# Linear attention with a gated FFN: the last batch's output projection in one fp32 matmul a chunk, half of its z products on GpSimd, and a new order of the instructions

### What does this kernel compute?

```python
# attention, on layernorm(x); 16 heads of 64
q = elu(x @ Wq) + 1;  k = elu(x @ Wk) + 1;  v = x @ Wv;  g = sigmoid(x @ Wg + bg)
kv    = einsum('bhnd,bhne->bhde', k, v)
z     = 1 / clip(einsum('bhnd,bhd->bhn', q, k.sum(-2)), 1e-6)
out   = einsum('bhnd,bhde->bhne', q * 64**-0.5, kv) * z[..., None] * g
attn  = out.reshape(b, n, 1024) @ Wo
x1    = x + layernorm(attn)
# FFN, on y = layernorm(x1), y_prev = y of the token before
xr = mu_r * y + (1 - mu_r) * y_prev;  xk = mu_k * y + (1 - mu_k) * y_prev
ffn   = sigmoid(xr @ W_r.T) * (relu(xk @ W_k.T) ** 2 @ W_v.T)
out   = x1 + layernorm(ffn)
```

### What does the change do?

For the last batch alone, the output projection drops the split: one fp32 matmul a chunk, with the weights `wo_f` (centred by `centre_wo`, not rounded) and with the gated chunk `o` as it is. `round_o` and `rest_o` of the last batch are gone. `wo_f` gets a buffer of its own; it lay in the last two chunks of `th`. The odd chunks' product with z moves from VectorE to GpSimd. Beside that, the lists of all engines are in another order, at the start, in the loop and at the end.

```diff
-        wo_f = th[:, NC - 2:NC, :].rearrange("p s n -> p (s n)")
+        wo_f = sb("wo_f", [P, HD])[:, :]
...
+            def end_project_out(c):
+                if c == 0:
+                    pe.wait_ge(x1_ready, NT * (B - 1))
+                    pe.wait_ge(wo_cent, 2)
+                if c % 2:
+                    pe.wait_ge(last["o"], c // 2 + 1)
+                else:
+                    pe.wait_ge(o_ready, NC * (B - 1) + c // 2 + 1)
+                pe.matmul(dbank[:, :], wo_f[:, P * c:P * c + P], o[:, c, :],
+                          start=c == 0, stop=c == NC - 1).then_inc(o_used, 1)
...
@@ TensorE, final()
                 project_g(B - 1, 1, 5)
+                project_g(B - 1, 1, 6)
                 numerators(B - 1, 0, ybank[2:4])
                 numerators(B - 1, 1, abank)
-                project_g(B - 1, 1, 6)
                 project_g(B - 1, 1, 7)
+                end_project_out(0)
                 tail_x2(B - 2)
                 numerators(B - 1, 2, ybank[2:4])
                 numerators(B - 1, 3, abank)
-                project_out(B - 1, 0)
+                end_project_out(1)
+                end_project_out(2)
                 tail_k(B - 2)
-                project_out(B - 1, 1)
-                project_out(B - 1, 2)
+                end_project_out(3)
                 tail_r(B - 2)
+                end_project_out(4)
                 tail_v(B - 2)
-                project_out(B - 1, 3)
-                project_out(B - 1, 4)
-                project_out(B - 1, 5)
-                project_out(B - 1, 6)
-                project_out(B - 1, 7)
+                end_project_out(5)
+                end_project_out(6)
+                end_project_out(7)
...
@@ ScalarE, final(): the eight round_o(B - 1, c) are gone, e.g.
-                round_o(B - 1, 0)
-                round_o(B - 1, 1)
...
@@ VectorE, final()
+                gate_z(B - 1, 0)
                 gate_numerator(B - 1, 2, abank)
                 gate_numerator(B - 1, 3, abank)
-                gate_z(B - 1, 0)
-                gate_z(B - 1, 1)
                 gate_z(B - 1, 2)
-                gate_z(B - 1, 3)
+                gate_numerator(B - 1, 4, ybank[2:4])
                 shift_k(B - 2)
                 shift_r(B - 2)
-                gate_numerator(B - 1, 4, ybank[2:4])
+                gate_numerator(B - 1, 5, ybank[2:4])
+                gate_numerator(B - 1, 6, abank)
+                gate_numerator(B - 1, 7, abank)
                 gate_z(B - 1, 4)
-                gate_numerator(B - 1, 5, ybank[2:4])
-                gate_z(B - 1, 5)
-                gate_numerator(B - 1, 6, abank)
                 gate_z(B - 1, 6)
-                gate_numerator(B - 1, 7, abank)
-                gate_z(B - 1, 7)
...
@@ GpSimd
+            def end_gate_z(c):
+                pool.wait_ge(gn_ready, NC * (B - 1) + c + 1)
+                pool.wait_ge(z_in[c // 2], 32 * B)
+                pool.tensor_tensor(o[:, c, :], th[:, c, :], z[:, c, :], ALU.mult).then_inc(last["o"], 1)
...
-                rest_o(B - 1, 0)
...
-                rest_o(B - 1, 7)
+                end_gate_z(1)
+                end_gate_z(3)
+                end_gate_z(5)
+                end_gate_z(7)
...
@@ TensorE, body(): one of the places where the order alone changes
-                project_out(b - 1, 1)
-                project_q(b, par, 4)
                 if two:
                     tail_r(b - 2)
+                project_out(b - 1, 1)
+                project_q(b, par, 5)
                 ktv(b, 0)
                 ktv(b, 1)
                 project_out(b - 1, 2)
+                project_q(b, par, 6)
+                project_q(b, par, 7)
                 project_out(b - 1, 3)
+                project_out(b - 1, 4)
                 if two:
                     tail_v(b - 2)
-                project_q(b, par, 5)
-                project_q(b, par, 6)
-                project_out(b - 1, 4)
                 project_out(b - 1, 5)
-                project_q(b, par, 7)
```

More of the change, by code:

```diff
@@ L536, in first @@
                 warm_start()
+                transpose_x0(0)
+                transpose_x0(1)
                 centre("k", 0)
-                transpose_x0(1)
-                transpose_x0(0)
                 centre("k", 1)
@@ L551, in first @@
                 project_k(0, 0, 6)
+                add_ktx(0, 0)
+                add_ktx(0, 1)
                 project_k(0, 0, 7)
-                add_ktx(0, 0)
                 centre("v", 0)
-                add_ktx(0, 1)
                 add_ktx(0, 2)
                 add_ktx(0, 3)
-                centre("v", 1)
                 project_q(0, 0, 0)
                 project_q(0, 0, 1)
+                centre("v", 1)
+                project_q(0, 0, 2)
+                project_q(0, 0, 3)
                 add_ktx(0, 4)
                 add_ktx(0, 5)
-                project_q(0, 0, 2)
-                project_q(0, 0, 3)
+                project_q(0, 0, 4)
                 add_ktx(0, 6)
-                project_q(0, 0, 4)
                 project_q(0, 0, 5)
-                transpose_wm()
                 add_ktx(0, 7)
                 project_q(0, 0, 6)
+                transpose_wm()
                 project_q(0, 0, 7)
@@ L579, in body @@
             def body(b, par, two):
+                transpose_x(b)
                 project_g(b - 1, 1 - par, 3)
@@ L607, in body @@
                 add_ktx(b, 5)
-                add_ktx(b, 6)
                 project_q(b, par, 2)
                 project_q(b, par, 3)
+                add_ktx(b, 6)
                 add_ktx(b, 7)
@@ L638, in final @@
             def final():
+                transpose_x(B - 1)
                 project_g(B - 2, 0, 3)
                 project_g(B - 2, 0, 4)
-                transpose_x(B - 1)
                 project_g(B - 2, 0, 5)
@@ L653, in final @@
                 numerators(B - 2, 3, (dbank, sbank), other=True)
+                add_ktx(B - 1, 0)
                 project_k(B - 1, 1, 5)
-                add_ktx(B - 1, 0)
                 tail_x2(B - 3)
+                project_k(B - 1, 1, 6)
                 add_ktx(B - 1, 1)
-                project_k(B - 1, 1, 6)
                 project_k(B - 1, 1, 7)
@@ L669, in final @@
                 add_ktx(B - 1, 5)
+                tail_r(B - 3)
                 project_q(B - 1, 1, 3)
                 project_q(B - 1, 1, 4)
-                tail_r(B - 3)
                 add_ktx(B - 1, 6)
-                add_ktx(B - 1, 7)
                 project_q(B - 1, 1, 5)
@@ L678, in final @@
                 project_out(B - 2, 3)
+                project_q(B - 1, 1, 6)
                 project_out(B - 2, 4)
-                project_q(B - 1, 1, 6)
+                add_ktx(B - 1, 7)
                 project_q(B - 1, 1, 7)
@@ L719, in final @@
                 end_k(1)
+                end_v(0)
                 end_r(0)
-                end_v(0)
                 end_r(1)
@@ L925, in first @@
                 zero_g()
+                split_xt0(1)
+                split_x(0)
+                split_xt0(0)
                 round_w("k", 0)
                 round_w("k", 1)
-                split_xt0(1)
-                split_xt0(0)
                 round_w("q", 0)
                 round_w("q", 1)
-                split_x(0)
                 exp_k(0, 0)
@@ L938, in first @@
                 round_k(0, 1)
+                round_w("g", 0)
                 round_k(0, 2)
                 round_k(0, 3)
-                round_w("g", 0)
                 exp_k(0, 4)
+                round_w("g", 1)
                 exp_k(0, 5)
-                round_w("g", 1)
                 exp_k(0, 6)
+                round_k(0, 4)
                 exp_k(0, 7)
+                round_k(0, 5)
                 round_w("v", 0)
-                round_k(0, 4)
-                round_k(0, 5)
-                round_w("v", 1)
                 exp_q(0, 0)
@@ L957, in first @@
                 exp_q(0, 4)
+                round_w("v", 1)
                 exp_q(0, 5)
@@ L967, in first @@
                 round_wo()
+                take_wm()
             def body(b, par, two):
+                split_x(b)
                 tanh_g(b - 1, 3)
                 tanh_g(b - 1, 4)
-                split_x(b)
                 split_xt(b, par)
@@ L990, in body @@
                 round_k(b, 4)
+                round_k(b, 5)
                 exp_k(b, 6)
                 exp_k(b, 7)
-                round_k(b, 5)
                 round_k(b, 6)
                 round_k(b, 7)
+                round_o(b - 1, 1)
                 exp_q(b, 0)
@@ L1000, in body @@
                     take_prev_k(b - 2)
-                round_o(b - 1, 1)
                 exp_q(b, 2)
+                exp_q(b, 3)
+                if two:
+                    take_k(b - 2)
                 round_o(b - 1, 2)
@@ L1005, in body @@
                 if two:
-                    take_k(b - 2)
                     square_k(b - 2)
-                exp_q(b, 3)
                 exp_q(b, 4)
+                round_o(b - 1, 4)
```

(94 more changed lines are left out.)

27 lines of the change are left out of this document (4 added, 23 removed).

### What does the profiler show before the change?

How to read it: one execution, slowest core, us unless ns; L and a number is a source line. 1 busy time by engine, 2 the same in 40 slices (tenths; PEclk the granted TensorE clock), 3 DMA queues, 4 the chain that set the end, 5 groups by cost and what they waited for, 6 DMA issues and landing times. The chain is left out here.

```text
span 359.0 us, 7656 instructions
## 1 busy us (share of the span) xinstructions
PE 339.1 (94%) x2271; PEld 243.0 (68%) x2271; DVE 287.4 (80%) x691; ACT 268.8 (75%) x476; POOL 241.8 (67%) x252
## 2 busy tenths in 40 slices
PE   5999999999999999999999999999999989997753
PEld 4776667775888578875788477865788458754533
DVE  5877399769987899869887899779986898579665
ACT  6976786668976898679876898679868897658322
POOL 2481469926976678946976677856975479826833
PEclk9999999999999999999999999999999999999996
DMA  7500190009300580009200670019100750066001
GB/s 259 144 3 1 46 231 22 1 6 222 73 0 3 124 204 0 3 18 229 79 0 0 146 179 0 0 42 238 47 3 4 171 123 4 2 160 136 3 1 58
DMA packets 26752, 26.79 MB, mean 75 GB/s; under 512 B 3553, under 2 KB 18017, under 8 KB 26722
## 3 DMA queue, kind: packets, MB, share of 16 engines
q1 hardware_dynamic: 26048, 26.03, 30.1%
q10 hardware_dynamic: 674, 0.40, 0.4%
HBM read 24.06 MB, written 2.36 MB: 74 GB/s over the span
## 5 line engine op out<-in xcount | busy, mean ns | idle before, releaser
L1632 POOL TENSOR_TENSOR k_lo<-k,k_hi 128x512 fp32r<-128x512 f32 x64 | 88.0, 1399 | 28.1 <-ACT k_hi L801 27.9
L1638 POOL TENSOR_TENSOR o_lo<-gate_out,o_hi 128x512 fp32r<-128x512 f32 x64 | 86.3, 1377 | 13.0 <-ACT o_hi L834 13.0
L809 ACT ACTIVATE e<-bank,minus 128x512 f32<-128x512 f32 x64 | 43.5, 686 | 22.7 <-PE bank L280 21.8
L1253 DVE TENSOR_TENSOR gate_out<-gate_out,z 128x512 f32<-128x512 f32 x64 | 54.5, 888 | 0.5 <-DMA z<-z_all 0.2
L278 PE MATMUL bank<-xt_hi,whi 128*128 128x512 f32 x128 | 53.7, 419 | 0.0
L1215 DVE SCALAR_TENSOR_TENSOR q<-e,bank 128x512 f32<-128x512 f32 x64 | 43.5, 682 | 12.5 <-ACT e L809 11.7
L820 ACT ACTIVATE gate_out<-bank,bias 128x512 f32<-128x512 f32 x64 | 42.1, 689 | 13.9 <-PE bank L280 13.5
L280 PE MATMUL bank<-xt_hi,wlo 128*128 128x512 f32 x128 | 50.7, 396 | 0.0
L279 PE MATMUL bank<-xt_lo,whi 128*128 128x512 f32 x128 | 50.6, 396 | 0.0
L795 ACT ACTIVATE e<-bank,minus 128x512 f32<-128x512 f32 x64 | 42.3, 684 | 8.7 <-PE bank L280 8.5
L1209 DVE SCALAR_TENSOR_TENSOR k<-e,bank 128x512 f32<-128x512 f32 x64 | 42.6, 684 | 3.5 <-ACT e L795 3.0
(11 more groups left out here) (124 smaller groups left out, 688.4 us busy)
## 6 DMA issues: line engine op xcount, KB each, us to landing
z<-z_all SPq DMA_DIRECT2D x64, 256.0 KB, 5.4
x_res<-in_L_attn_x_dram SPq DMA_DIRECT2D x8, 256.0 KB, 7.1
x_in<-in_L_attn_x_dram SPq DMA_DIRECT2D x7, 256.0 KB, 6.9
out_dram<-y_out SPq DMA_DIRECT2D x6, 256.0 KB, 6.9
tail<-in_L_attn_Wk_dram SPq DMA_DIRECT2D x1, 512.0 KB, 4.8
tail<-in_L_attn_Wq_dram SPq DMA_DIRECT2D x1, 512.0 KB, 5.8
tail<-in_L_attn_Wg_dram SPq DMA_DIRECT2D x1, 512.0 KB, 6.6
tail<-in_L_attn_Wv_dram SPq DMA_DIRECT2D x1, 512.0 KB, 7.4
```

Of the source, the lines that this page charges most:

```text
L809: act.activation(e[:, c % RING, :], ybank[c % 2][:, :], ACT.Exp, bias=minus1[:, 0:1]).then_inc(eq_ready, 1)
L1253: dve.tensor_tensor(o[:, c, :], th[:, c, :], z[:, c, :], ALU.mult).then_inc(o_ready, 1)
L1632: pool.tensor_tensor(k_lo[:, i % RING, :], k[:, i % RING, :], k_hi[:, i % RING, :].bitcast(F32), ALU.subtract).then_inc(klo_ready, 1)
L1638: pool.tensor_tensor(o_lo[:, c % RING, :], o[:, c, :], o_hi[:, c % RING, :].bitcast(F32), ALU.subtract).then_inc(olo_ready, 1)
```

### What were the times without the change?

| quantity | value |
|---|---|
| time, median of 3 runs | 365.99 us (362.26 to 366.86) |
| the profiled execution | 360.85 us, span 359.0 us |
| TensorE busy (matmul) | 339.1 us, 94% |
| VectorE busy | 287.4 us, 80% |
| ScalarE busy | 268.8 us, 75% |
| GpSimd busy | 241.8 us, 67% |

### What was predicted before the run?

TensorE was taken to bound the loop, GpSimd the last batch's end before the change. From 366 us, 2.2 us off the end and 1 us off the opening and reordered loop gave 362.8 us, range 358 to 366.

### Did it help?

Change in run time: +0.87%.

The changed kernel takes 366.98 us (median of 22 runs, 364.29 to 370.08), the kernel before 364.10 us over its own 22 runs (361.42 to 368.19). The ratio is 1.0087, 95% interval 1.0059 to 1.0115: slower, by 3.2 us by this ratio and 2.9 us by the medians. Medians here are over all executions, and the ratios leave out those in a slow state, over 1.5% above the fastest of the same kernel. The spans of the two profiled executions are 362.5 and 359.0 us.

What follows compares the result with a forecast made beforehand.

Steps and rivals of the forecast that it cites:

- the last batch's projection: Last batch's end: GpSimd stops being the limit, attention leaves PSUM near 337.0 instead of 339.24 us, 2.2 us gained.
- the opening stage: Kernel's start: the new order only swaps neighbours, allowed 0.5 us.
- the loop: Loop: TensorE is busy 41.00 of 41 us, reordering alone changes nothing, within 1 us either way over seven batches.
- 3.3 us of idle time that mostly closes: Last batch's end: TensorE idles 3.3 us of 20; this mostly closes, and the dearer matmuls are paid out of it.
- 1.5 us more of matmuls: Last batch's projection: eight fp32 matmuls cost TensorE 7.2 against 5.7 us, 1.5 us more.
- The half clock feared for these matmuls: Last batch's projection: fp32 matmuls about 2.2 us each, 17.6 us for eight, TensorE limits the end, about 370 us.
- the 17 us chain behind them unchanged: After attention leaves PSUM, to the kernel's end: the chain takes 17 us and does not change.

### Why was the prediction wrong?

It said: 362.8 us, some 1% under the 366 us of the first three runs (22 runs have since put the kernel before at 364.10 us), 2.2 us of it from the last batch's projection and 1 us from the opening stage and the loop. Measured: 366.98 us against 364.10, ratio 1.0087, slower and outside the range of 358 to 366 us.

**The main cause.** The change also gave the opening of the last batch, from the seventh batch's reciprocal to the last one's, a new order of instructions on all engines, and this order loses more than the new projection gains. With that opening alone put back to its old order, the changed kernel took 363.52 us and 0.9922 (0.9865 to 0.9978) of the kernel before, where the whole change takes 1.0087 and, measured again, 1.0030 (0.9987 to 1.0074). In the traces the stretch takes 38.51 to 38.91 us with the old opening (four kernels) and 40.09 to 42.24 us with all of the new one (three traces).

How the order costs time is in part shown. VectorE's fourth gating, on which TensorE's numerators wait, stands behind three products with z, 2.1 us of work that TensorE does not wait for. That move and the one of an elu, alone, lengthened the stretch by 1.4 us in the trace; in the timed executions no difference could be told (0.9931 against 0.9921). And ScalarE's first rounding of k stands behind three exponentials and four normalisations, so that GpSimd idles 4.35 us and starts late. In two of the three traces the third product had first waited 0.22 and 0.47 us for the load of z, then ran beside GpSimd, and took 1.80 and 1.55 us instead of 0.7: there TensorE waits 2.8 us in one piece, its granted clock then fell to between 0.52 and 0.62 for 4 us, and the stretch takes 42.2 us. In the third trace the product met neither, TensorE waits 1.6 us, the clock stayed at 1.00, and the stretch takes 40.1 us. With the two VectorE instructions put back the stretch was still 41.92 us, with a fallen clock, and the kernel took 0.9973 (0.9934 to 1.0013) of before; with ScalarE's list put back as well it was 39.87 us with the clock at 1.00, and the kernel took 0.9897 (0.9865 to 0.9929). So ScalarE's list costs time, shown by that pair of kernels; that it does so through GpSimd and the clock is read from the traces and not tested, and ScalarE's list was not put back without the two instructions.

**The projection: right in direction and nearly in size.** The forecast was that GpSimd's remainders (11.8 us) stop being the limit and that attention leaves PSUM 2.2 us earlier in the same stretch. It was 2.51 us (25.08 to 22.57), and 22.55 to 22.58 in each of nine traces; with the new projection alone the kernel took 361.76 us, 0.9882 (0.9815 to 0.9948) of before. The forecast was made up of 3.3 us of idle time that mostly closes and 1.5 us more of matmuls. In this stretch TensorE's idle time fell by 3.1 us, from 4.3 to 1.2, and its busy time rose by 0.6 us, from 20.77 to 21.41: the growth of TensorE's work was put too high, and so the gain a little too low. GpSimd's four products took 6.4 us, forecast some 6. A fp32 matmul of 512 columns in a row was put at 0.9 us. The last three chunks took 2.74 us as six records, the last of them 0.59 us long, so 2.15 us over five starts, 0.43 us a record and 0.86 us a matmul:

```profile
339.06 2.74 PE L479 MATMUL bank<-gate_out,wo_f 128*128 128x512 f32 x6
```

The half clock feared for these matmuls did not come: the granted clock was 1.00 from the eighth reciprocal to the copy, in each of the nine traces that have them. (That rival was priced at about 370 us; 17.6 instead of 7.2 us of matmuls is 10.4 us more than the forecast of 362.8 us, so by its own terms some 373 us.)

**The loop: right.** It was to change nothing because TensorE is busy for all of 41 us. From the second to the sixth reciprocal both kernels take 40 us a batch. Start and body together gave 0.83 us up to the sixth reciprocal, 0.66 us of it ahead of the second. The forecast counted 1 us for the two, but nothing in it works that gain out: it expected nothing from the loop and allowed the start 0.5 us. That it came near is luck.

**The step that failed: the new order ahead of the last projection was priced for the start and the loop alone, and the last batch's opening had no line at all.** "The opening stage only swaps neighbours" was said of the kernel's start. The forecast knew three places, the start, the loop, and the end block, and the reason that it gave for "I expect nothing", TensorE is full, was read from a window in the loop and silently covered the last batch's opening too. That opening is not full. The kernel before, its window from 284 to 292 us (length, PE, PEld, DVE, ACT, POOL busy, granted clock, DMA share, GB/s) and TensorE's waits in the opening:

```profile
284.00:292.00 8.00, 6.79 (x37) 3.54 (x36) 7.92 (x15) 7.58 (x15) 4.55 (x4) 1.00 1.01 227
...
PE bank L284 <- DVE gate_out L1247: 0.8, 1, 0.8
PE bank L278 <- DVE k L1209: 0.4, 1, 0.4
```

TensorE already waits 0.8 and 0.4 us there, VectorE is busy for 7.92 of the 8 us, and the load of z keeps the DMA engines busy at the same time. In place of nothing, the new order there cost 1.6 to 3.7 us of the stretch, and putting it back took the kernel from slower than before to 0.9922 of it.

**The second miss: "the 17 us chain behind them unchanged".** From the copy at 339.24 us to the end of the span at 359.0 us the chain was 19.76 us before, not 17, and it is 20.67 us in the changed kernel. With its old order behind the new projection it took 20.04 to 20.37 us, with the new one 20.67 to 21.20. In the new list of TensorE the W_v product of the first half stands ahead of the W_r product, and the mix waits for the tanh of the latter; the changed kernel's timeline, and then the first mix of the kernel with the old chain, start, body and projection new:

```profile
353.22 1.22 PE L503 MATMUL bank<-wm_t,k_act 128*128 128x128 f32 x4
354.23 1.39 PE L503 MATMUL bank<-wm_t,tail 128*128 128x128 f32 x8
...
355.27 0.77 ACT L927 ACTIVATE tail<-bank 128x256 f32<-128x256 f32 x2 [0.83 <-PE bank L503]
...
355.79 0.42 DVE L1363 SCALAR_TENSOR_TENSOR mix_t<-tail,bank 128x256 f32<-128x256 f32 x1 [0.90 <-ACT tail L927]
```

```profile
353.55 0.42 DVE L1363 SCALAR_TENSOR_TENSOR mix_t<-tail,bank 128x256 f32<-128x256 f32 x1
```

The first mix starts 13.96 us behind the copy (at 341.83 us) with the new order and 13.32 us behind it (at 340.23 us) with the old one. The orders of VectorE and ScalarE in the chain changed as well; which of the three costs how much was not tried apart, and the timed executions do not settle the chain's share.

**What was no cause.** The largest difference between the first two traces, 44.13 against 39.78 us in the seventh batch, is there with the old loop body too (44.01 us with the new projection alone), and in all nine traces other than that of before it takes over 41.5 us. In the changed kernel's trace two products with z waited 0.79 us for its load and then took 3.45 us beside GpSimd, the meeting that also lengthens the last batch's opening; in the trace of before there was no such wait. A reader of two traces alone would have blamed the new body.

**What stays open.** The pieces from traces, -0.8, +1.6 to +3.7, -2.5 and +0.9 to +1.4, sum to between -0.8 and +1.8 us, and the first measurement says +3.2 (2.1 to 4.2), the second +1.1 (-0.5 to +2.7). What the timed executions lose beyond the profiled ones was not seen. Nor is it seen why putting the opening back gained 1.1 to 1.6% between different rounds, 4 to 6 us, where its stretch became 1.2 to 3.3 us shorter. The granted clock of the timed executions points one way: its median over the span was 0.978 in both sets of the changed kernel, 0.984 to 0.985 in the three later sets of the kernel before, 0.986 with the new projection alone, and 0.988 with the two VectorE instructions and ScalarE's list put back. How much TensorE's and GpSimd's own orders cost in the opening was not tried apart; with them still new the stretch was 39.87 us, and with the whole opening old 38.91 us.

### What carries over to other kernels?

A change to one block that comes with re-sorted instruction lists is two changes: cut them apart in the forecast, and price each stretch by its own limit, as a stretch outside the loop has slack that the loop lacks and can lose microseconds by order alone. Do not put an instruction that a waiting engine needs behind ones that nobody waits for yet, and least of all behind one that may itself wait for a load; and before a difference between two traces is put down to a change, see whether it is there in a third trace that lacks that part of the change.

### What did the runs show of the hardware?

- The wait can cost twice. In the last batch's opening, after a single wait of TensorE of 2.80 and 2.81 us the granted clock was between 0.52 and 0.62 for the next 4 us (twice seen); after single waits of 1.6 and 1.7 us in the same place it stayed at 1.00 (twice seen), but after two waits of 0.65 and 1.51 us, 3 us apart, it was 0.59 and 0.56. After a wait of 2.7 us in the seventh batch it fell in five traces of seven: there the stretch took 44.0 to 44.2 us at a mean granted clock of 0.96, and 42.8 us at 1.00 in the other two, so one fall cost 1.2 to 1.4 us beyond the wait. The Trainium skill, page "TensorE: Matmul & The Clock Gate", section "What's actually happening", states that the idle state of TensorE is the throttled one and that activity releases it; the fall behind the long waits agrees, and the traces add that the same wait does not always bring it.
- VectorE's fp32 product of two operands in SBUF took 0.66 to 0.69 us alone. Of those that began while a GpSimd instruction of the same size ran (30 in the changed kernel's trace) some kept that and others took up to 1.78 us; the two of the last batch's opening took 1.55 and 1.80 us. Gatings with one operand in PSUM kept 0.68 us beside GpSimd in the same trace. The Trainium skill, page "SBUF — State Buffer", section "SBUF: two separate sides", describes one pair of SBUF ports that the two engines hold for a whole instruction by turns; the lengthened product and the unchanged gating agree with it.
